# First stage of an attention and expert kernel: ScalarE's parts and gelus in another order, and no fallback layer for 256 tokens

**Profile.** One profiled execution on the slowest core, in us unless ns is written; L12 is line 12 of the kernel. 1 busy time (PEld: TensorE's weight loads), 2 busy tenths in 40 slices (PEclk: granted clock), 3 DMA queues, 4 the chain that ended last, 5 costly groups with the idle time before them and its releaser, 6 DMA issues. The chain is left out here.

```text
span 499.1 us, 10164 instructions
## 1 busy us (share of the span) xinstructions
PE 425.9 (85%) x3350; PEld 223.4 (45%) x3350; DVE 354.9 (71%) x772; ACT 340.2 (68%) x406; POOL 246.3 (49%) x252
## 2 busy tenths in 40 slices
PE   2989598879797916799999939999999999999994
PEld 1566545344352503455565523444443434444442
DVE  5674875578797943978888845778777777677775
ACT  2465543767686723488887828887878887888780
POOL 6477000677777788800000037716547465665671
PEclk9989798988897965899999968999999999999998
DMA  6868467432488792225342001372747474756001
GB/s 189 307 217 263 113 201 246 122 96 77 73 164 146 148 154 51 70 77 148 114 113 78 16 22 37 78 165 46 170 107 153 100 153 95 147 111 128 24 2 42
DMA packets 45615, 59.41 MB, mean 119 GB/s; under 512 B 9530, under 2 KB 37644, under 8 KB 44412
## 3 DMA queue, kind: packets, MB, share of 16 engines
q1 hardware_dynamic: 40332, 56.08, 46.1%
q0 software_dynamic: 4096, 2.62, 2.6%
q10 hardware_dynamic: 1152, 0.26, 0.3%
HBM read 44.00 MB, written 20.71 MB: 130 GB/s over the span
## 5 line engine op out<-in xcount | busy, mean ns | idle before, releaser
L1425 ACT ACTIVATE pb<-ps 128x1024 f32<-128x1024 f32 x160 | 155.4, 1024 | 30.3 <-PE ps L1547 30.3
L1460 DVE TENSOR_TENSOR pb<-pb,keep_min 128x512 f32<-128x512 f32 (+1 forms) x160 | 105.3, 669 | 58.9 <-ACT pb L1425 58.4
L1091 ACT ACTIVATE cp<-pm 128x1024 bf16<-128x1024 f32 x112 | 110.9, 1022 | 45.1 <-PE pm L1153 39.6
L1547 PE MATMUL ps<-qT,kT 74*128 74x384 bf16 (+3 forms) x512 | 96.0, 308 | 3.7 <-ACTq L1415 2.1
L924 POOL DMA_INDIRECT xg_d<-xn_all,idx x64 | 65.8, 1028 | 60.4 <-issue 60.4
L958 DVE TENSOR_REDUCE blkmax<-pm 128x8 f32<-128x1024 f32 x48 | 58.7, 1222 | 44.9 <-PE pm L1153 44.6
L1565 PE MATMUL po<-pb,v_s 128*32 128x512 f32 (+3 forms) x1024 | 89.3, 445 | 0.7 <-DVE pb L1460 0.7
L1391 POOL DMA_INDIRECT g<-y_d,idx_s x64 | 70.5, 1102 | 23.9 <-issue 17.1
L1547 PEld LDWEIGHTS ps<-qT,kT 74*128 74x128 bf16 x512 | 37.8, 98 | 76.7 <-ACT pb L1425 47.5
L1144 PE MATMUL pm<-mk,mq 32*128 32x128 bf16 (+3 forms) x512 | 43.5, 315 | 19.3 <-DMA mk<-kp_d 9.1
L1153 PE MATMUL pm<-hide,ident_bf 128*128 128x256 bf16 (+1 forms) x320 | 48.5, 265 | 0.0
(11 more groups left out here) (142 smaller groups left out, 570.3 us busy)
## 6 DMA issues: line engine op xcount, KB each, us to landing
qT<-qp_d SPq DMA_DIRECT2D x24, 384.0 KB
kT<-kp_d SPq DMA_DIRECT2D x24, 384.0 KB
mq<-qp_d SPq DMA_DIRECT2D x64, 64.0 KB, 3.1
mk<-kp_d SPq DMA_DIRECT2D x64, 64.0 KB, 3.2
w_s<-in_L_ffn_W_dram SPq DMA_DIRECT2D x16, 256.0 KB, 3.2
qp_d<-parts SPq DMA_DIRECT2D x8, 384.0 KB, 2.8
kp_d<-parts SPq DMA_DIRECT2D x8, 384.0 KB, 3.4
xT<-xnT_d SPq DMA_DIRECT2D x12, 256.0 KB, 4.7
```

The lines of the kernel that those rows point to most:

```text
L1091: act.activation(cp[:, y % NCP, :, :], pm[:, bank:bank + 2, :].rearrange("p a (b c) -> p (a b) c", c=P), ACT.Copy).then_inc(b_cp, 1)
L1425: act.activation(pb[:, r, :], ps[:, s:s + 2, :].rearrange("p a c -> p (a c)"), ACT.Exp).then_inc(a_e, 1)
L1460: dve.tensor_tensor(v, v, m, ALU.min).then_inc(a_m, 1)
L1547: mm = pe.matmul(o, kT[0:SROWS, k % 2, h, kt * P:(kt + 1) * P], qT[0:SROWS, k % 2, h, 0:nq], start=(c0 % 512 == 0), stop=True, skip_group_ ...
```

**Timings so far.**

| | before |
|---|---|
| time, median of 3 | 503.66 us (500.94 to 505.59) |
| profiled execution, its own time | 500.97 us |
| its span | 499.1 us |
| PE / DVE / ACT / POOL busy in the span | 425.9 / 354.9 / 340.2 / 246.3 us |
| PE / DVE / ACT / POOL busy, 0 to 92 us | 69.75 / 56.40 / 43.30 / 35.31 us |
| granted TensorE clock, 0 to 92 us | 0.93 of full speed |
| DMA, 0 to 92 us | 0.68 of 16 engines, 216 GB/s |

**Computes.**

```python
xn = _layernorm(x, axis=-1)                    # x: 8 x 512 x 128
x = x + attn(xn, Wq, bq, Wk, bk, Wv, bv, Wo, bo, attn_scale) + ffn(xn, Wr, W1, b1, W2, b2, fw1, fb1, fw2, fb2)

# attn: 16 heads of 8, masked softmax
q = (x @ Wq.T + bq).reshape(B, T, H, D)
k = (x @ Wk.T + bk).reshape(B, T, H, D)
v = (x @ Wv.T + bv).reshape(B, T, H, D)
scores = jnp.einsum('bqhd,bkhd->bhqk', q, k) * attn_scale[0]
attn = jax.nn.softmax(jnp.where(mask, -jnp.inf, scores), axis=-1)
out = jnp.einsum('bhqk,bkhd->bqhd', attn, v).reshape(B, T, C) @ Wo.T + bo

# ffn: 8 experts, top 2, CAP = 320 rows for each expert
probs = jax.nn.softmax(xf @ Wr, axis=-1)
scores, experts = jax.lax.top_k(probs, TOP_K)
y_fb = jax.nn.gelu(xf @ fw1 + fb1, approximate=False) @ fw2 + fb2
for e in range(N_EXPERTS):
    eligible = (experts == e).any(-1) & ~fb_mask
    rank = jnp.cumsum(eligible.astype(jnp.int32)) - 1
    overflow = eligible & (rank >= CAP)
    fb_mask = fb_mask | overflow
    y = jnp.where(overflow[:, None], y_fb, y)
    # the kept rows: gelu(xf[idx] @ W1[e] + b1[e]) @ W2[e] + b2[e], weighted and added to y
```

**Patch.** ScalarE's helpers `first_parts(n)` and `second_parts(n)` (both projections of a batch at once) become `first(n, m)` and `second(n, m)`, and they and the gelus are given one by one in another order. VectorE and TensorE take the rows of the first two batches before the scaling of the q weights; VectorE waits for the broadcast bias rows later. For the first 256 tokens (two tiles of the first batch) the fallback layer isn't computed, and their rows of `yfb_all` are set to zero; the pieces on TensorE are numbered anew.

```diff
+            def first_tile(f):
+                return CAP // P if f == 0 else 0
...
                 pool.memset(zeros, 0.0).then_inc(s_zero, 1)
+                pool.memset(yfb_all[:, 0:CAP // P, :], 0.0).then_inc(s_const, 1)
...
                 def fallback_out(f):
                     dve.wait_ge(s_y, f + 1)
-                    dve.tensor_tensor(yfb_all[:, f * TPB:(f + 1) * TPB, :],
-                                      py[:, 0, :].rearrange("p (j c) -> p j c", c=P),
-                                      bcast("fb2").unsqueeze(1).to_broadcast([P, TPB, P]), ALU.add).then_inc(s_yc, 1)
+                    t0 = first_tile(f)
+                    dve.tensor_tensor(yfb_all[:, f * TPB + t0:(f + 1) * TPB, :],
+                                      py[:, 0, t0 * P:].rearrange("p (j c) -> p j c", c=P),
+                                      bcast("fb2").unsqueeze(1).to_broadcast([P, TPB - t0, P]), ALU.add).then_inc(s_yc, 1)
...
                 normalise(0)
+                normalise(1)
                 scale_q()
                 statistics(2)
-                normalise(1)
-                dve.wait_ge(s_bcr, 16 * 4)
                 split(0, (nothing, lambda: normalise(2), lambda: normalise(3), nothing), lambda: statistics(3))
                 split(1, (nothing, lambda: normalise(4), lambda: normalise(5), nothing), lambda: statistics(4))
                 split(2, (nothing, lambda: normalise(6), lambda: normalise(7), nothing), nothing)
-                split(3, (nothing, nothing, nothing, shift_logits), lambda: fallback_out(0))
-                split(4, (probabilities, lambda: largest(0), lambda: largest(1), shares), nothing)
+                split(3, (nothing, nothing, nothing, shift_logits), nothing)
+                dve.wait_ge(s_bcr, 16 * 4)
+                split(4, (probabilities, lambda: fallback_out(0), lambda: largest(0), lambda: largest(1)), shares)
                 split(5, tuple(lambda e=e: ranks(e) for e in range(0, 4)), lambda: fallback_out(1))
-                split(6, tuple(lambda e=e: ranks(e) for e in range(4, 8)), lambda: fallback_out(2))
-                split(7, (lambda: ranks(E), chosen_slots, kept_slots, skip_others), nothing)
+                split(6, tuple(lambda e=e: ranks(e) for e in range(4, 8)), nothing)
+                split(7, (lambda: ranks(E), chosen_slots, kept_slots, skip_others), lambda: fallback_out(2))
                 fallback_out(3)
...
                 copy_xnT(0)
                 copy_xnT(1)
                 act.wait_ge(s_sq, 2)
-                first_parts(0)
-                second_parts(0)
+                first(0, 0)
+                first(0, 1)
+                first(1, 0)
+                second(0, 0)
                 copy_xnT(2)
+                second(0, 1)
+                gelus(0, (0,))
                 copy_xnT(3)
-                first_parts(1)
-                gelus(0, (0, 1))
-                second_parts(1)
+                gelus(0, (1,))
+                first(1, 1)
+                second(1, 0)
+                first(2, 0)
+                second(1, 1)
                 copy_xnT(4)
+                gelus(0, (2,))
                 copy_xnT(5)
-                first_parts(2)
-                gelus(0, (2, 3))
-                second_parts(2)
+                second(2, 0)
+                gelus(0, (3,))
+                first(2, 1)
+                first(3, 0)
+                second(2, 1)
                 copy_xnT(6)
+                second(3, 0)
                 copy_xnT(7)
-                first_parts(3)
-                second_parts(3)
-                gelus(1, (0, 1))
-                first_parts(4)
+                first(3, 1)
+                first(4, 0)
+                second(3, 1)
+                first(4, 1)
+                second(4, 0)
+                gelus(1, (0,))
                 act.wait_ge(s_z, 1)
                 act.activation(pr[:, :, :], tmp[:, :, :], ACT.Exp).then_inc(s_e, 1)
-                second_parts(4)
-                gelus(1, (2, 3))
-                first_parts(5)
-                second_parts(5)
-                gelus(2, (0, 1))
-                first_parts(6)
-                gelus(2, (2, 3))
-                second_parts(6)
-                first_parts(7)
+                second(4, 1)
+                gelus(1, (1,))
+                gelus(1, (2,))
+                gelus(1, (3,))
+                first(5, 0)
+                second(5, 0)
+                first(5, 1)
+                second(5, 1)
+                first(6, 0)
+                gelus(2, (0,))
+                first(6, 1)
+                gelus(2, (1,))
+                second(6, 0)
+                gelus(2, (2,))
+                second(6, 1)
+                gelus(2, (3,))
+                first(7, 0)
+                second(7, 0)
+                first(7, 1)
+                second(7, 1)
                 gelus(3, (0,))
-                second_parts(7)
-                gelus(3, (1, 2, 3))
+                gelus(3, (1,))
+                gelus(3, (2,))
+                gelus(3, (3,))
...
                     if f or c >= 2:
                         pe.wait_ge(s_g, FC * f + c)
-                    pe.matmul(ph[:, c % 2, :], fw1_s[:, c * P:(c + 1) * P], xnT[:, f * T:(f + 1) * T],
+                    t0 = first_tile(f) * P
+                    pe.matmul(ph[:, c % 2, t0:], fw1_s[:, c * P:(c + 1) * P], xnT[:, f * T + t0:(f + 1) * T],
                               start=True, stop=True).then_inc(s_h, 1)
...
                 def fb_second(f, t):
-                    if t == 0:
+                    if t == first_tile(f):
                         pe.wait_ge(s_g, FC * f + FC + 1)
                         pe.wait_ge(s_yc, f + 1)
...
+                PIECES = [at for f in range(B // 2) for at in [(fb_first, f, c) for c in range(FC)]
+                          + [(fb_second, f, t) for t in range(first_tile(f), TPB)]]
...
                 transpose_xn(0)
+                transpose_xn(1)
                 pe.wait_ge(s_wl, 16)
                 pe.wait_ge(s_wtc, 2)
                 pe.wait_ge(s_sq, 2)
-                transpose_xn(1)
                 for m in range(2):
                     project(0, m)
...
-                step(3, (6, 7, 8, 9, 10), ())
-                step(4, (11, 12, 13, 14, 15), ())
-                pe.wait_ge(s_const, 5)
-                step(5, (16, 17, 18, 19), (0, 1, 2))
+                step(3, (6, 7, 8, 9), ())
+                step(4, (10, 11, 12, 13), ())
+                pe.wait_ge(s_const, 6)
+                step(5, (14, 15, 16, 17), (0, 1, 2))
                 rank(3)
-                step(6, (20, 21, 22, 23), (4, 5, 6))
+                step(6, (18, 19, 20, 21), (4, 5, 6))
                 rank(7)
-                for i in range(24, 4 * (FC + TPB)):
+                for i in range(22, len(PIECES)):
                     piece(i)
```

More of the change, by code:

```diff
@@ L469, in shift_logits @@
                     dve.wait_ge(s_lg, B)
-                    dve.wait_ge(s_const, 5)
+                    dve.wait_ge(s_const, 6)
                     ch.inc(dve.memset(fb, 0.0))
@@ L600, in copy_xnT, with first, second @@
                     act.activation(xnT[:, n * T:(n + 1) * T], pt[:, 0, :], ACT.Copy).then_inc(s_xnT, 1)
-                def first_parts(n):
-                    if n >= 2:
+                def first(n, m):
+                    if n >= 2 and m == 0:
                         act.wait_ge(s_st[n % 2], 64 * (n // 2))
[L606 to L614, removed]
+                    col = BQC if m == 0 else BKC
+                    act.wait_ge(s_qk, 2 * n + m + 1)
+                    act.activation(parts[:, n % 2, m, 0, :], pq[:, pa_bank(n, m), :], ACT.Identity,
+                                   bias=bT[:, col:col + 1]).then_inc(s_p1, 1)
+                def second(n, m):
+                    act.wait_ge(s_r1, 2 * n + m + 1)
+                    act.activation(parts[:, n % 2, m, 1, :], rem[:, m, :], ACT.Copy).then_inc(s_p2, 1)
                 def gelus(f, chunks):
@@ L620, in gelus @@
                             act.wait_ge(s_y, f)
-                        act.activation(hfb[:, c, :], ph[:, c % 2, :], ACT.Gelu,
+                        t0 = first_tile(f) * P
+                        act.activation(hfb[:, c, t0:], ph[:, c % 2, t0:], ACT.Gelu,
                                        bias=bT[:, FB1C + c:FB1C + c + 1]).then_inc(s_g, 1)
@@ L690, in fb_second @@
                         mm.then_inc(s_y, 1)
+                PIECES = [at for f in range(B // 2) for at in [(fb_first, f, c) for c in range(FC)]
+                          + [(fb_second, f, t) for t in range(first_tile(f), TPB)]]
                 def piece(i):
[L693 to L697, removed]
+                    part, f, j = PIECES[i]
+                    part(f, j)
                 def transpose_xn(n):
```

**Predicted.** The prediction took TensorE to bound the first stage, whose gain the whole kernel shares. Its terms, 3.5 + 2 + 2 - 1.9 - 1 = 4.6 us gained, gave 499.0 us, from 494.5 to 503.0.

**After the run.** Run time went up by 3.0%.

The changed kernel took 516.91 us (median of 4, 514.19 to 519.16) against 504.62 us of the kernel before (median of 4): ratio 1.0301, 95% interval 1.0248 to 1.0354. It is slower: by 12.3 us in the medians, by 3.0% in the ratio. A median is over all executions and a ratio compares executions in the faster of two states alone, so a ratio here isn't the quotient of the two medians beside it. The profiled execution took 519.16 us, the slowest of the four.

The account below looks back on a forecast made before the run.

Parts of the forecast that it names:

- the earlier rows of the second batch: At the front, TensorE's transposes wait 3.87 us for VectorE's rows; normalising these before the third chunk's statistics gains 2 us.
- 3.5 + 2 + 2 = 7.5 us: Gains in the first stage: 3.5 us work removed, 2 us at the front, 2 us of ScalarE's wait before the exponential.
- the hole before the second layer: TensorE's 5.37 us wait before 56.17 for gelus behind the exponential; it stays in kind but starts earlier.
- 3.5 us of removed work: Ahead of TensorE's hole, two second-layer tiles and half of four first-layer products go: 3.5 us with overlap taken off.
- two times 2 us of shorter waits: 2 us from TensorE's front wait for rows, 2 us from ScalarE's 4.01 us wait for a fallback product before the exponential.
- 1 us lost for the parts ahead of the last gelus: At the first stage's end, ScalarE's four last-batch parts, which wait for a store, precede the last gelus: 1 us lost.
- The price of the gelu behind the exponential: On TensorE, one first-layer product and one projection move from before the hole to behind it: 1.9 us paid back.
- The strongest way to the other side: Stores and ScalarE's strict order become the limit; parts hold up gelus eight times by 0.8 us: 507 us, no own chance.

**Why the prediction was wrong.**

The prediction was 499.0 us (494.5 to 503.0) against 503.66 us before. The kernel took 516.91 us, 12.3 us more than the 504.62 us of the kernel before, measured with it.

The main cause is ScalarE's new order of parts, copies and gelus. With that order alone put back, and the smaller fallback layer and the rows ahead kept, the kernel took 502.24 us, 14.7 us less; in the profiled executions the second stage started at 84.26 instead of 101.10 us. With the rows of the second batch put back to their old place instead, it stayed at 516.58 us.

**What was right.** The prediction said that the kernel gains or loses what the end of the first stage gains or loses: the second stage started 12.34 us later, and the medians differ by 12.3 us. It gave 2 us to the earlier rows of the second batch: with ScalarE's new order, and TensorE at its full rate before 20 us, the exponential's table load started at 52.08 us with these rows ahead and at 54.24 without, in one execution each. The gains of the rest of the change exist: with ScalarE's old order the wait of 3.87 us at the front fell to 1.4, the exponential's table load came 5.2 us earlier than before and the second stage 4.5 us, where 3.5 + 2 + 2 = 7.5 us had been summed up; so they came, about a third smaller, by single executions; for the same instructions this table load varied by up to 2.2 us. On the whole time the interval (0.9916 to 1.0036) doesn't resolve them.

**The step that failed** is the one that the hole before the second layer "starts earlier", by 3.5 us of removed work and two times 2 us of shorter waits. It took the work ahead of the hole as bound by TensorE and the new order of ScalarE as neutral there. The exponential's table load started at 54.26 us instead of 49.08. ScalarE's first part of batch n+2 waits for the store of batch n, and the new order puts that part ahead of the copies of transposed rows (and of a second part) without which the DMA queue, which has its own fixed order, can't give out the store of batch n+1. The stores thus ran one after the other with ScalarE's work between them: parts started after waits at 30.64, 39.73 and 49.61 us, where the kernel before had none. With the second parts alone moved ahead, 7.9 of 10.5 us of waits for stores stayed; with the copies ahead too, 2.7 us stayed. In time this gave less than in waits: the table load started at 52.08 us with the new order, at 48.52 with the second parts ahead (49.91 in another execution) and at 47.53 with the copies too, as ScalarE then waited for TensorE instead (3.01 us in one place). The 52.08 us are of the kernel in which only the last third of ScalarE's order is put back; up to there it runs the instructions of the changed kernel, whose table load came at 54.26. So of the 10.35 us between the changed order and the old one (54.26 to 43.91) about 2.2 belong to that execution, some 4.6 to the chain of stores (52.08 to 47.53), and 3.3 to 3.6 to the rest of the front; each of these is good to about 2 us.

**That rest was not isolated.** In the traces, the new order puts the first second part behind the first part of batch 1; ScalarE idles ahead of that first part (4.43 us in the changed kernel, 1.96 us with TensorE at its full rate), VectorE's third part and the next rows stand behind it, and TensorE's transposes of two later batches waited 1.67 and 2.38 us for their rows in the kernel with parts, copies, last third and one gelu put back. This is argued from the rows, no run changed it alone.

**The end of the stage was mis-sized.** The prediction took 1 us lost for the parts ahead of the last gelus. It was 4.6 us in the changed kernel: with ScalarE's order of the last third put back, table load to second stage fell from 46.84 to 42.27 us. Much of that is TensorE's rate and not the waits: with the second parts and the copies of transposed rows moved ahead and the new last third kept, the same hole of 2.75 us was followed by products at full rate (eight in 1.16 us instead of 2.08, granted clock 1.00 instead of 0.54), and the stretch took 43.41 us, 1.1 us more than 42.27. With only the second parts moved ahead it took 48.52. VectorE gives a remainder only between two steps of the chain of ranks, each of which waits for a product of TensorE; TensorE's next product waits for a gelu; and that gelu stood behind the part that waits for the remainder. The three engines waited around the circle (3.40 and 7.67 us on ScalarE, 5.17 us on VectorE, 2.75 and 1.94 us on TensorE). The prediction named the store as what the last parts wait for, the one wait for a store that the kernel before showed; here it is 0.53 us of that stretch.

**The price of the gelu behind the exponential** was forecast as 1.9 us, for a product and a projection that move behind the hole. Taking one gelu ahead again gave 2.1 us from the table load to the second stage (42.12 to 40.01), and 2.5 us at the start of the second stage. This term was sized about right, as far as single executions show it.

**The strongest way to the other side** named the right kind of cause, ScalarE's strict order with parts that hold up gelus, but priced it at eight waits of 0.8 us for a remainder, 507 us. The waits that counted were 2.4 to 7.7 us long, as each went round a loop over two or three engines; and the three longer holes of TensorE (5.12, 4.63 and 2.75 us) were paid once more in its clock, 0.54 to 0.60 of full speed in the stretches with the products behind them (behind the one hole of the kernel before it was 0.68, from 58 to 64 us). The Trainium skill, "TensorE: Matmul & The Clock Gate", section "HAM oscillation — how this bites in real kernels", describes waits after which TensorE starts slowly again each time. The granted clock of these stretches agrees; in the kernel with second parts and copies moved ahead it does not, as it read 1.00 behind the hole of 2.75 us.

**What to carry to other kernels.**

Before an instruction is moved ahead on an engine with a fixed order, follow what its wait needs all the way round: here a part that waits for a store stood ahead of a copy that the DMA queue gives out before the next store, and two buffers no longer overlapped. Instructions that feed another engine (gelus, copies) belong ahead of those that wait on a slow round trip, and the order of the DMA queue counts as an engine's order. A wait that the old trace doesn't show has a price in the new order all the same, and on TensorE it can be paid a second time in the products behind it: the same hole of 2.75 us was followed by eight products in 2.08 us in one kernel and in 1.16 us in another. A place whose price is read from one execution each way has an error of that size.

**What the runs showed of the hardware.**

TensorE's rate can be the lower one where the record of the granted clock says 1.00. The changed kernel and the one in which only ScalarE's order in the last third of the stage is put back give all engines the same instructions until there. TensorE's timelines, first the changed kernel, then the other:

```profile
18.52 2.05 PE L743 MATMUL pq<-xnT,wT 128*128 128x512 f32 x2
20.37 1.06 PE L736 MATMUL pt<-ident,xn_all 128*128 128x128 f32 x4
```

```profile
17.53 1.10 PE L743 MATMUL pq<-xnT,wT 128*128 128x512 f32 x2
18.48 0.60 PE L736 MATMUL pt<-ident,xn_all 128*128 128x128 f32 x4
```

and the window of the changed kernel:

```profile
18.00:22.00 4.00, 4.00 (x12) 1.00 0.74 292
```

The same projection took 2.05 us in one execution and 1.10 us in the other, the same four transposes 1.06 and 0.60 us, and in the first the window still shows 1.00. The slow rate lasted there until about 26 us (a projection at 24.88 still took 1.91 us). The exponential's table load came 2.2 us later. The Trainium skill, "TensorE: Matmul & The Clock Gate", section "Seeing it yourself", calls the clock's trace events on this chip unreliable; these rows agree.
